# A two-layer interaction network on eight cores: the last tile's sum re-ordered, the warm-up split in two, first weights asked for earlier, slab 1 turned two steps later

## The chip, the cores and the metric

The kernel runs on the eight cores of one Trainium2 chip. The batch of 1024 rows is split, 128 rows to a core; every core runs the same program on its own rows, and nothing passes between cores. The metric is the device time of one execution in microseconds, which is that of the slowest core.

## The reference

Each batch row has 32 fields, and each field looks up a vector of 32 numbers in a table of its own. With `x0[b, h, d]` for these vectors, two layers of a compressed interaction network follow, and a small MLP:

```python
def _cin_forward(inputs, filters):         # filters: [1, 32*32, 128] and [1, 32*128, 128]
    x0 = inputs
    prev = inputs
    outs = []
    for W in filters:
        z = jnp.einsum('bhd,bmd->bhmd', x0, prev)
        b, h, m, d = z.shape
        z = z.reshape(b, h * m, d)
        cur = jax.nn.relu(jnp.einsum('bpd,pn->bnd', z, W[0]))
        prev = cur
        outs.append(cur)
    return jnp.sum(jnp.concatenate(outs, axis=1), axis=-1)
...
h = jnp.concatenate([z, dense_ctx], axis=1)          # 256 + 16 columns
h = jnp.maximum(h @ W_top1 + b_top1, 0.0)            # 512
h = jnp.maximum(h @ W_top2 + b_top2, 0.0)            # 256
y = h @ W_top3
```

## The kernel before, in words

**Slabs, tiles, steps.** A core's 128 rows are cut into 8 slabs of 16 rows; a slab has 16 x 32 = 512 columns (row, d). The columns of a slab are cut into 4 tiles of 128, so that there are 32 tiles, numbered 0 to 31. Layer 2 of a tile is done in 8 steps of 4 fields each, 32 steps to a slab, 256 in all. In `layer2` (L980 to L982) a step is three matmuls of 128x512 into one of 6 PSUM banks: high half of layer 1's output with the high half of the weights W1, high with low, low with high. The product with x0, which the reference does ahead of the matmul, is done behind it: every bank is multiplied by a column of x0 per field, on ScalarE (`multiply`, L626, steps marked A) or on VectorE (`multiply_add`, L802, steps marked D, which adds into the tile's first product). `FIRST_ROLES`, `ROLES` and `LAST_ROLES` say which steps are A and which D. A bank is free again when its step has been multiplied: step s waits for step s - 6.

**Sums of a tile.** The products of a tile are added on GpSimd: most tiles by a DMA that accumulates (`add_slots`, L544) and then `add_rest` (L553, L557), the last two without the DMA. `fold` (L530, L535) then halves 512 columns to 256 and to 128. `add_tile` (L822, L825) on VectorE applies the ReLU and adds the tile to its group's sum. Tile 30 is summed by `add_product` (L519, L523) and `fold` on GpSimd. Tile 31 is summed by `fold_last` on VectorE: two additions (L836) for the products 1 to 3, two halvings (L839, L842); its product 0 is added by TensorE against the identity (L1036), and TensorE adds the folded rest as well (L1040). After `add_tile` of tiles 30 and 31, `sum_layer2` (L992), the MLP's first layer (L1022), its second (L1060) and its third (L1066) follow.

**The start.** SyncE asks for the ids (L472), waits for them, asks for `folds` and `tails` (the weights of layer 1, L474, L475), waits for the gathers of the first half of slab 0, asks for the first of four pieces of W1 (`read_w1`, L437, 512 KB each), waits for the second half, and asks for the other three pieces, `last_folds` (L481) and `small` (L482). GpSimd adds the table offsets to the ids (L574), issues four gathers (L503, two for each half of slab 0) and adds the two halves of `folds` to `w0` (L581). VectorE, in `turn_half`, transposes a half (`transpose_twice`, L722) and makes its pair products (`multiply_columns`, L740, five instructions); TensorE transposes these (`transpose_columns`, L931); ScalarE and VectorE copy them out of PSUM (`copy_pairs`, L640, and `copy_first_pairs`, L744); TensorE does layer 1 of the half (`first_layer1`, L941). ScalarE's `finish_first` (L645, L646) and VectorE's `split_first` (L769) make its output ready. W1 is split into a high half by ScalarE (`round_w1`, L606, one call for each of 8 steps) and a low half by VectorE (`low_w1`, L703). `W1_HIGH` and `W1_LOW` say where in their engine's order these calls stand. TensorE begins with `WARM_UP` transposes of the identity (L997), which compute nothing that is used.

**Slab 1** is made in the same way as slab 0, but in one piece and between the steps of slab 0; `EARLY_LEAD[1]` says how many steps ahead of slab 1's first step (step 32) each part stands in the order of its engine: "x0" and "multiply" on VectorE, "copy" on ScalarE, "transpose" and "layer 1" (L951) on TensorE. The later slabs take their shifted fields from memory instead: SyncE writes the gathered rows out (L445), reads windows of them (L456, L459), and VectorE multiplies them (`multiply_pairs`, L751). Their layer 1 is L959.

All engines run their instructions in the order written, with semaphores between them.

Of the kernel before, what the change touches and what calls it, by code (L numbers as in the profile page):

```python
# [7 lines left out]
P = 128  # L8
# [4 lines left out]
ALU = mybir.AluOpType  # L13
# [80 lines left out]
def sums_before(tile):  # L94
# [13 lines left out]
    1: LEAD | {"x0": [28], "multiply": [28, 27, 26, 25, 24], "copy": [26, 24, 22, 20, 18],  # L108
               "transpose": [24, 22, 20, 18, 16], "layer 1": [14, 13, 12, 11, 10], "finish": [7], "low": [6],
# [9 lines left out]
WARM_UP = 38  # L119
# [9 lines left out]
W1_HIGH = [0, 2, 6]  # L129
# [120 lines left out]
def build_program(nc, dense_t, ids_t, table, folds_in, tails_in, last_folds_in, w1_in, small_in,  # L250
                  top1_in, top1_d_in, top2_in, out):
    ctx = ExitStack()
    with ctx:
# [180 lines left out]
        def _(sp):  # L434
# [38 lines left out]
            sp.wait_ge(ids_loaded, 16)  # L473
# [3 lines left out]
            read_w1(0)  # L477
            sp.wait_ge(gathered_half[1], 16 * HALF_GATHERS)
            for i in range(1, W1_PIECES):
                read_w1(i)  # L480
# [20 lines left out]
        def _(pool):  # L501
# [59 lines left out]
            def add_up_last():  # L561

                add_rest(BY_DMA - 1)
                for i in range(additions(BY_DMA)):
                    add_product(BY_DMA, i)
                for i in range(2):
                    fold(BY_DMA, i)
# [131 lines left out]
        def _(dve):  # L699
# [106 lines left out]
            def add_tile(tile):  # L806

                group = group_of(tile)
                first = tile == 0 or group_of(tile - 1) < group
                last = tile == LAST_TILE or group_of(tile + 1) > group  # L810
                so_far = acc2_ps
                to = acc2[:, group % 2, :] if last or tile == LAST_TILE - 1 else acc2_ps
                if tile == LAST_TILE:
                    dve.wait_ge(last_summed, 1)
                    cur2_tile = layer1_ps[:, 0:UNITS]
                    so_far = to
                else:
                    dve.wait_ge(folds_done, 2 * (tile + 1))
                    cur2_tile = cur2[:, tile % 2, :]
                if first:  # L820
                    wait(dve, sum2_done, group)
                    nc.vector.tensor_scalar(to, cur2_tile, 0.0, None, ALU.max).then_inc(acc2_added, 1)  # L822
                else:
                    dve.wait_ge(acc2_added, tile)
                    nc.vector.scalar_tensor_tensor(to, cur2_tile, 0.0, so_far, ALU.max, ALU.add).then_inc(acc2_added, 1)  # L825

            def fold_last():

                added = part[:, LAST_TILE % 2, :]
                mine = [prod[:, LAST_TILE % PROD_TILES, a, :] for a in range(len(a_steps(LAST_TILE)))]  # L830
                dve.wait_ge(folds_done, 2 * (LAST_TILE - 2) + 1)
                dve.wait_ge(prods_done, prods_before(ALL_TILES))
                for i, more in enumerate(mine[2:]):
                    if i > 0:
                        dve.wait_ge(last_added, i)
                    nc.vector.tensor_tensor(added, mine[1] if i == 0 else added, more, ALU.add).then_inc(last_added, 1)  # L836
                dve.wait_ge(last_added, len(mine) - 2)
                dve.wait_ge(folds_done, 2 * LAST_TILE)
                nc.vector.tensor_tensor(folded[:], added[:, 0:2 * UNITS], added[:, 2 * UNITS:],  # L839
                                        ALU.add).then_inc(last_folded, 1)  # L840
                dve.wait_ge(last_folded, 1)
                nc.vector.tensor_tensor(cur2[:, LAST_TILE % 2, :], folded[:, 0:UNITS], folded[:, UNITS:],  # L842
                                        ALU.add).then_inc(last_folded, 1)
# [9 lines left out]

            turn_half(0)
# [4 lines left out]
            for k in range(W1_LOW[0]):  # L859
                low_w1(k)  # L860
# [52 lines left out]
        def _(pe):  # L913
# [82 lines left out]
            for _ in range(WARM_UP):  # L996
                nc.tensor.transpose(sums_ps[:, 0:P], ident[:], ident[:])  # L997
# [121 lines left out]
```

## Time and profile before

| | us |
|---|---|
| median of three runs | 247.55 (247.52 to 249.2) |
| the profiled execution, its own time | 247.98 |
| span of its slowest core (5), first to last instruction | 246.2 |
| spans of the eight cores | 242.5 to 246.2 |
| TensorE busy on core 5 | 234.7 (95%) |
| VectorE, ScalarE, GpSimd busy on core 5 | 190.0, 176.3, 166.6 |

The profile follows one execution. The time that counts is that of the slowest core, so a stall matters on the core where it ends last, and only if it reaches the end. TensorE's busy time includes overlap of pipelined matmuls. A bracket at the end of a timeline row gives the idle time of that engine just before it, and what ended it.

### The profile page before, as it was taken

How to read it: one execution, taken by the hardware profiler on the slowest of the kernel's cores; microseconds unless marked ns; L12 is line 12 of the kernel's file. 1: busy time of each engine (PE TensorE's matmuls, PEld its weight loads, DVE VectorE, ACT ScalarE, POOL GpSimd, SP SyncE). 2: the span in 40 equal slices, each digit the busy share in tenths (PEclk: the TensorE clock that was granted, in tenths of full speed). 3: DMA queues.
4: the chain of work that ended last, by engine and by line, in shares of the span. 5: the costliest groups of instructions: out<-in, count | busy, mean ns of one | idle time of the engine just before them, and what ended most of it. 6: DMA issues, size and time to landing. Idle time of an engine off the chain costs nothing.

```text
span 246.2 us, 3851 instructions; the slowest of 8 cores (242.5 to 246.2 us)
## 1 busy us (share of the span) xinstructions
PE 234.7 (95%) x1002; PEld 181.1 (74%) x1002; DVE 190.0 (77%) x588; ACT 176.3 (72%) x611; POOL 166.6 (68%) x178
## 2 busy tenths in 40 slices
PE   7896799999997999999999999999999999999976
PEld 7774575777785777877788678877887788888865
DVE  0776974799589996989696979899877658789930
ACT  2259694696699568995899669966997689886511
POOL 5645429488986989588969883857666755777800
PEclk9999999999999999999999999999999999999967
DMA  3384169279677354996596467964444443544000
GB/s 87 100 206 114 19 113 245 76 145 262 154 172 217 75 107 91 187 288 180 109 238 149 91 116 147 235 149 85 88 85 87 85 85 75 100 85 87 3 0 0
DMA packets 13672, 30.36 MB, mean 123 GB/s; under 512 B 2273, under 2 KB 4354, under 8 KB 13650
## 3 DMA queue, kind: packets, MB, share of 16 engines
q0 software_dynamic: 5344, 16.26, 35.7%
q1 hardware_dynamic: 8306, 13.86, 20.2%
q8 instruction: 8, 0.13, 0.2%
q14 instruction: 14, 0.11, 0.2%
HBM read 13.59 MB, written 0.79 MB: 58 GB/s over the span
## 4 chain that ended last, share of the span: by engine, by line
PE 79%; DVE 8%; issue 6%; DMA 3%; ACT 2%; SPq 0%
PE mix L980 22%; PE mix L981 21%; PE mix L982 21%; PE layer_ps L959 8%; DVE prod L802 4%; DMA prod<-in_w 2%; PE layer_ps L951 2%; PE mix L1022 1%; DVE w_lo L703 1%; ACT prod L626 1%; PE mix L1060 1%; DVE pairs L751 1%; PE layer_ps L931 1%; DVE part L836 1%; DMA ids_sb<-in_ids_t 1%
## 5 line engine op out<-in xcount | busy, mean ns | idle before, releaser
L626 ACT ACTIVATE prod<-mix,x 128x128 f32<-128x128 f32 x420 | 116.5, 387 | 31.1 <-PE mix L982 29.6
L980 PE MATMUL mix<-w_hi,cur_hi 128*128 128x512 f32 x256 | 113.1, 442 | 3.4 <-DVE prod L802 1.4
L802 DVE SCALAR_TENSOR_TENSOR prod<-mix,x,prod 128x128 f32<-128x128 f32 x348 | 95.2, 342 | 23.5 <-ACT prod L626 17.6
L982 PE MATMUL mix<-w_hi,cur_lo 128*128 128x512 f32 x256 | 100.2, 391 | 0.0
L981 PE MATMUL mix<-w_lo,cur_hi 128*128 128x512 f32 x256 | 100.2, 391 | 0.0
L980 PEld LDWEIGHTS mix<-w_hi,cur_hi 128*128 128x128 f32 x256 | 48.1, 188 | 21.9 <-issue 7.9
L981 PEld LDWEIGHTS mix<-w_lo,cur_hi 128*128 128x128 f32 x256 | 48.2, 188 | 15.2 <-issue 6.7
L982 PEld LDWEIGHTS mix<-w_hi,cur_lo 128*128 128x128 f32 x256 | 48.0, 188 | 10.5
L544 POOL DMA_DIRECT2D prod<-prod x30 | 28.1, 936 | 39.3 <-DVE prod L802 33.1
L553 POOL TENSOR_TENSOR part<-prod 128x512 f32<-128x512 f32 x30 | 48.1, 1603 | 3.7 <-DMA prod<-prod 3.7
L626 ACT ACTIVATE prod<-mix,x_twice 128x128 f32<-128x128 f32 x144 | 40.0, 400 | 9.7 <-PE mix L982 9.2
L503 POOL DMA_INDIRECT land<-in_table,idx x32 | 34.6, 1080 | 13.1 <-DVE turning L740 3.4
L802 DVE SCALAR_TENSOR_TENSOR prod<-mix,x_twice,prod 128x128 f32<-128x128 f32 x112 | 31.1, 341 | 9.9 <-PE mix L982 5.5
L530 POOL TENSOR_TENSOR folded<-part 128x256 f32<-128x256 f32 x31 | 25.2, 814 | 4.4
L751 DVE TENSOR_TENSOR pairs<-window,base 128x512 f32<-128x512 f32 x24 | 26.3, 1097 | 0.9 <-DMA window<-fields_scratch 0.9
L959 PE MATMUL layer_ps<-pairs,w 128*128 128x512 f32 x48 | 24.5, 590 | 0.0
L557 POOL TENSOR_TENSOR part<-part,prod 128x512 f32<-128x512 f32 x14 | 19.7, 1404 | 2.0
L535 POOL TENSOR_TENSOR cur<-folded 128x128 f32<-128x128 f32 x31 | 14.9, 482 | 2.4
L959 PEld LDWEIGHTS layer_ps<-pairs,w 128*128 128x128 f32 x48 | 9.0, 188 | 2.1
L997 PE MATMUL sums_ps<-ident 128*128 128x128 f32 x38 | 7.2, 380 | 1.5 <-POOL ident L571 1.5
L640 ACT ACTIVATE pairs<-mix 128x256 f32<-128x256 f32 (+1 forms) x6 | 2.2, 384 | 8.7 <-PE mix L931 8.5
L997 PEld LDWEIGHTS sums_ps<-ident 128*128 128x128 f32 x38 | 7.0, 207 | 1.5 <-POOL ident L571 1.5
(81 smaller groups left out, 133.6 us busy)
## 6 DMA issues: line engine op xcount, KB each, us to landing
prod<-prod POOLq DMA_DIRECT2D x30, 512.0 KB
window<-fields_scratch SPq DMA_DIRECT2D x24, 256.0 KB, 5.3
prod<-in_w SPq DMA_DIRECT2D x4, 512.0 KB, 7.0
base<-fields_scratch SPq DMA_DIRECT2D x6, 256.0 KB, 3.5
top<-in_top SPq DMA_DIRECT2D x2, 512.0 KB, 7.7
fields_scratch<-land SPq DMA_DIRECT2D x12, 64.0 KB
base_last<-fields_scratch SPq DMA_DIRECT2D x9, 64.0 KB, 3.3
window_last<-fields_scratch SPq DMA_DIRECT2D x9, 64.0 KB, 3.0
```

What stands on the lines that cost most here:

```text
L503: nc.gpsimd.indirect_dma_start(out=land[:, g, :], out_offset=None, in_=table, in_offset=bass.IndirectOffsetOnAxis(ap=idx[:, g:g + 1].bitca ...
L530: nc.gpsimd.tensor_tensor(folded[:], part[:, tile % 2, 0:2 * UNITS], part[:, tile % 2, 2 * UNITS:], ALU.add).then_inc(folds_done, 1)
L544: nc.gpsimd.dma_start(slots[:, 0:half], slots[:, half:], accum_op=ALU.add).then_inc(slots_added[tile % 2], 16)
L553: nc.gpsimd.tensor_tensor(total, mine[0], mine[1], ALU.add).then_inc(sums_done, 1)
L557: nc.gpsimd.tensor_tensor(total, total, more, ALU.add).then_inc(sums_done, 1)
L626: op = nc.scalar.activation(prod[:, tile % PROD_TILES, i, cols], mix[(n * STEPS + s) % MIX_BANKS][:, cols], ACT.Copy, scale=scale_of(n, j, h))
L751: nc.vector.tensor_tensor(by_tile(pairs[:, n % 2, i, :]), by_row(window[:, n % 2, i, :]), by_row(base[:, n % 2, :]), ALU.mult).then_inc(pa ...
L802: nc.vector.scalar_tensor_tensor(so_far, mix[(n * STEPS + s) % MIX_BANKS][:, cols], scale_of(n, j, h), so_far, ALU.mult, ALU.add).then_inc ...
L959: nc.tensor.matmul(layer1_ps[:], filter0(t), pairs[:, n % 2, t, :], start=(t == 0), stop=False)
L980: nc.tensor.matmul(bank[:], hi, w1_hi[:, cols], start=True, stop=False)
L981: nc.tensor.matmul(bank[:], hi, w1_lo[:, cols], start=False, stop=False)
L982: nc.tensor.matmul(bank[:], lo, w1_hi[:, cols], start=False, stop=True).then_inc(mix_done, 1)
```

## The change

It has four parts.

1. SyncE asks for W1's first piece and for `folds` and `tails` straight behind the ids, without the wait for the ids; W1's second piece is asked for where the first was, and the last two behind the second half's gathers. ScalarE rounds steps 0 and 1 of W1 ahead of the first copies, steps 2 and 3 ahead of `finish_first(0)`, 4 and 5 ahead of `finish_first(1)`. VectorE makes the low half of steps 0 and 1 ahead of `turn_half(0)`; they stood behind `turn_half(1)`.
2. The warm-up has 40 transposes, then a wait for the first half's gathers, then 6 more.
3. Slab 1's transposition and first pair product move from step 4 to step 5, the later products from steps 5 to 8 to steps 7 to 13, and the copies, transposes and layer 1 matmuls by one or two steps.
4. GpSimd adds products 1 and 2 of tile 31 between the two additions of tile 30, and no longer folds tile 30. VectorE adds product 3 of tile 31, folds tile 31, and then folds tile 30.

```diff
 EARLY_LEAD = {
-    1: LEAD | {"x0": [28], "multiply": [28, 27, 26, 25, 24], "copy": [26, 24, 22, 20, 18],
-               "transpose": [24, 22, 20, 18, 16], "layer 1": [14, 13, 12, 11, 10], "finish": [7], "low": [6],
+    1: LEAD | {"x0": [27], "multiply": [27, 25, 23, 21, 19], "copy": [24, 22, 20, 18, 16],
+               "transpose": [22, 20, 18, 17, 15], "layer 1": [13, 12, 11, 10, 9], "finish": [7], "low": [6],
...
-WARM_UP = 38
+WARM_UP = [40, 6]
...
-W1_HIGH = [0, 2, 6]
+W1_HIGH = [2, 4, 6]
...
             sp.dma_start(ids_sb[:], ids_t).then_inc(ids_loaded, 16)
-            sp.wait_ge(ids_loaded, 16)
+            read_w1(0)
             sp.dma_start(folds[:], folds_in).then_inc(fold_loaded, 16)
             sp.dma_start(tails[:], tails_in).then_inc(fold_loaded, 16)
             sp.wait_ge(gathered_half[0], 16 * HALF_GATHERS)
-            read_w1(0)
+            read_w1(1)
             sp.wait_ge(gathered_half[1], 16 * HALF_GATHERS)
-            for i in range(1, W1_PIECES):
+            for i in range(2, W1_PIECES):
                 read_w1(i)
...
             def add_up_last():
                 add_rest(BY_DMA - 1)
-                for i in range(additions(BY_DMA)):
+                add_product(BY_DMA, 0)
+                pool.wait_ge(folds_done, 2 * (LAST_TILE - 2) + 1)
+                pool.wait_ge(prods_done, prods_before(LAST_TILE) + 3)
+                mine = [prod[:, LAST_TILE % PROD_TILES, a, :] for a in range(1, 3)]
+                nc.gpsimd.tensor_tensor(part[:, LAST_TILE % 2, :], mine[0], mine[1], ALU.add).then_inc(last_added, 1)
+                for i in range(1, additions(BY_DMA)):
                     add_product(BY_DMA, i)
-                for i in range(2):
-                    fold(BY_DMA, i)
...
-                    dve.wait_ge(folds_done, 2 * (tile + 1))
+                    if tile == BY_DMA:
+                        dve.wait_ge(last_folded, 4)
+                    else:
+                        dve.wait_ge(folds_done, 2 * (tile + 1))
...
-            def fold_last():
-
-                added = part[:, LAST_TILE % 2, :]
-                mine = [prod[:, LAST_TILE % PROD_TILES, a, :] for a in range(len(a_steps(LAST_TILE)))]
-                dve.wait_ge(folds_done, 2 * (LAST_TILE - 2) + 1)
-                dve.wait_ge(prods_done, prods_before(ALL_TILES))
-                for i, more in enumerate(mine[2:]):
-                    if i > 0:
-                        dve.wait_ge(last_added, i)
-                    nc.vector.tensor_tensor(added, mine[1] if i == 0 else added, more, ALU.add).then_inc(last_added, 1)
-                dve.wait_ge(last_added, len(mine) - 2)
-                dve.wait_ge(folds_done, 2 * LAST_TILE)
+            def fold_down(tile, so_far):
+
+                added = part[:, tile % 2, :]
+                wait(dve, last_folded, so_far)
                 nc.vector.tensor_tensor(folded[:], added[:, 0:2 * UNITS], added[:, 2 * UNITS:],
                                         ALU.add).then_inc(last_folded, 1)
-                dve.wait_ge(last_folded, 1)
-                nc.vector.tensor_tensor(cur2[:, LAST_TILE % 2, :], folded[:, 0:UNITS], folded[:, UNITS:],
+                dve.wait_ge(last_folded, so_far + 1)
+                nc.vector.tensor_tensor(cur2[:, tile % 2, :], folded[:, 0:UNITS], folded[:, UNITS:],
                                         ALU.add).then_inc(last_folded, 1)
+
+            def fold_last():
+
+                added = part[:, LAST_TILE % 2, :]
+                last = len(a_steps(LAST_TILE)) - 1
+                dve.wait_ge(prods_done, prods_before(ALL_TILES))
+                dve.wait_ge(last_added, 1)
+                nc.vector.tensor_tensor(added, added, prod[:, LAST_TILE % PROD_TILES, last, :], ALU.add).then_inc(last_added, 1)
+                dve.wait_ge(last_added, 2)
+                dve.wait_ge(folds_done, 2 * BY_DMA)
+                fold_down(LAST_TILE, 0)
+                dve.wait_ge(sums_done, sums_before(BY_DMA + 1))
+                fold_down(BY_DMA, 2)
...
+            for k in range(W1_LOW[0]):
+                low_w1(k)
             turn_half(0)
...
             turn_half(1)
-            for k in range(W1_LOW[0]):
-                low_w1(k)
             copy_half(1)
...
-            for _ in range(WARM_UP):
-                nc.tensor.transpose(sums_ps[:, 0:P], ident[:], ident[:])
+            for stage, count in enumerate(WARM_UP):
+                wait(pe, gathered_half[0], 16 * HALF_GATHERS * stage)
+                for _ in range(count):
+                    nc.tensor.transpose(sums_ps[:, 0:P], ident[:], ident[:])
```

## Rows read from the trace of the kernel before

**Rows 1.** First line of the page

```profile
span 246.2 us, 3851 instructions; the slowest of 8 cores (242.5 to 246.2 us)
```

**Rows 2.** Stretches, core 5: us; PE, PEld, DVE, ACT, POOL busy; PEclk; DMA share; GB/s

```profile
18.00:27.00 9.00, 5.75 (x23) 3.75 (x21) 6.62 (x19) 6.87 (x22) 5.63 (x5) 1.00 0.38 96
...
100.00:230.00 130.00, 130.00 (x549) 101.81 (x548) 108.42 (x354) 105.51 (x378) 93.15 (x101) 1.00 0.60 128
230.00:247.00 17.00, 12.53 (x61) 10.15 (x59) 6.24 (x17) 2.87 (x10) 3.40 (x4) 0.78 0.01 1
```

**Rows 3.** Timeline of core 5, TensorE at the start: start us, us, instruction

```profile
1.54 7.22 PE L997 MATMUL sums_ps<-ident 128*128 128x128 f32 x38 [1.54 <-POOL ident L571]
9.81 1.66 PE L931 MATMUL mix<-ident,turning 128*128 128x128 f32 x10 [1.05 <-DVE turning L740]
...
13.75 1.31 PE L931 MATMUL mix<-ident,turning 128*128 128x128 f32 x10
...
27.09 0.65 PE L931 MATMUL layer_ps<-ident,turning 128*128 128x128 f32 x4 [1.45 <-DVE turning L740]
```

**Rows 4.** Timeline of core 5, first pair product on VectorE beside GpSimd

```profile
7.74 2.02 DVE L740 TENSOR_TENSOR turning<-x_twice 128x256 f32<-128x256 f32 x1
8.18 1.28 POOL L581 TENSOR_TENSOR w<-folds 128x512 f32<-128x512 f32 x1
```

**Rows 5.** Timeline of core 5, ScalarE at the start

```profile
18.93 1.16 ACT L606 ACTIVATE w_hi<-prod 128x512 fp32r<-128x512 f32 x2 [1.42 <-DMA prod<-in_w]
...
20.52 1.14 ACT L626 ACTIVATE prod<-mix,x_twice 128x128 f32<-128x128 f32 x4
...
27.78 0.60 ACT L640 ACTIVATE pairs<-layer_ps 128x512 f32<-128x512 f32 x1 [1.98 <-PE layer_ps L931]
```

**Rows 6.** Timeline of cores 5, 6, 0 (two rows), 5, 0: L951, L751, L1022

```profile
36.85 1.02 PE L951 MATMUL layer_ps<-pairs,w 128*128 128x512 f32 x2
35.34 1.02 PE L951 MATMUL layer_ps<-pairs,w 128*128 128x512 f32 x2
37.00 1.02 PE L951 MATMUL layer_ps<-pairs,w 128*128 128x512 f32 x2
45.96 0.69 DVE L751 TENSOR_TENSOR pairs<-window,base 128x512 f32<-128x512 f32 x1 [1.42 <-DMA window<-fields_scratch]
230.78 0.39 PE L1022 MATMUL mix<-sum,top 128*128 128x128 f32 x2
231.50 0.39 PE L1022 MATMUL mix<-sum,top 128*128 128x128 f32 x2
```

**Rows 7.** Timeline of core 5, low half of W1 beside a gather; gathers by tile

```profile
23.24 1.28 DVE L703 TENSOR_TENSOR w_lo<-prod,w_hi 128x512 fp32r<-128x512 f32 x2
23.68 1.67 POOL L503 DMA_INDIRECT land<-in_table,idx  x1 [2.05 <-PE mix L982]
...
L503 POOL DMA_INDIRECT land<-in_table,idx x5: 941/952/1191, 3.3 to 11.1; - x5
```

**Rows 8.** Timeline of core 5, the last two tiles

```profile
230.70 1.27 POOL L523 TENSOR_TENSOR part<-part,prod 128x512 f32<-128x512 f32 x1
...
232.11 0.72 POOL L530 TENSOR_TENSOR folded<-part 128x256 f32<-128x256 f32 x1
232.22 1.17 DVE L836 TENSOR_TENSOR part<-prod 128x512 f32<-128x512 f32 x1
...
234.28 0.42 DVE L839 TENSOR_TENSOR folded<-part 128x256 f32<-128x256 f32 x1
...
235.61 0.29 DVE L825 SCALAR_TENSOR_TENSOR acc<-layer_ps,acc 128x128 f32<-128x128 f32 x1 [0.38 <-PE layer_ps L1040]
```

**Rows 9.** Line L437 on core 0: the four pieces of W1, issue to landing

```profile
DMA to landing us min/median/max: 3.6/6.8/9.2
```

**Rows 10.** Timeline of cores 5 and 1: the MLP's second layer

```profile
239.59 3.55 PE L1060 MATMUL mix<-h,top 128*128 128x128 f32 x16
237.46 2.02 PE L1060 MATMUL mix<-h,top 128*128 128x128 f32 x16
```

More of the change, by code:

```diff
@@ L825, in add_tile @@
                     nc.vector.scalar_tensor_tensor(to, cur2_tile, 0.0, so_far, ALU.max, ALU.add).then_inc(acc2_added, 1)
+            def fold_down(tile, so_far):
+                added = part[:, tile % 2, :]
+                wait(dve, last_folded, so_far)
+                nc.vector.tensor_tensor(folded[:], added[:, 0:2 * UNITS], added[:, 2 * UNITS:],
+                                        ALU.add).then_inc(last_folded, 1)
+                dve.wait_ge(last_folded, so_far + 1)
+                nc.vector.tensor_tensor(cur2[:, tile % 2, :], folded[:, 0:UNITS], folded[:, UNITS:],
+                                        ALU.add).then_inc(last_folded, 1)
             def fold_last():
                 added = part[:, LAST_TILE % 2, :]
-                mine = [prod[:, LAST_TILE % PROD_TILES, a, :] for a in range(len(a_steps(LAST_TILE)))]
-                dve.wait_ge(folds_done, 2 * (LAST_TILE - 2) + 1)
+                last = len(a_steps(LAST_TILE)) - 1
                 dve.wait_ge(prods_done, prods_before(ALL_TILES))
-                for i, more in enumerate(mine[2:]):
-                    if i > 0:
-                        dve.wait_ge(last_added, i)
-                    nc.vector.tensor_tensor(added, mine[1] if i == 0 else added, more, ALU.add).then_inc(last_added, 1)
-                dve.wait_ge(last_added, len(mine) - 2)
-                dve.wait_ge(folds_done, 2 * LAST_TILE)
-                nc.vector.tensor_tensor(folded[:], added[:, 0:2 * UNITS], added[:, 2 * UNITS:],
-                                        ALU.add).then_inc(last_folded, 1)
-                dve.wait_ge(last_folded, 1)
-                nc.vector.tensor_tensor(cur2[:, LAST_TILE % 2, :], folded[:, 0:UNITS], folded[:, UNITS:],
-                                        ALU.add).then_inc(last_folded, 1)
+                dve.wait_ge(last_added, 1)
[5 more added lines that the diff above has]
+                fold_down(BY_DMA, 2)
             def turn_half(half):
```

## The prediction, made blind

> **What bounds the kernel now.** I read the first line of the page, then the stretches of core 5, which is the slowest, and then the timeline at both ends. The span is 246.2 us [rows 1]; the profiled execution took 247.98, so 1.78 lie around the span, and it is 0.43 above the median of 247.55. From 100 to 230 us TensorE is busy all the time: 130.00 us hold 549 matmuls, 0.237 each, so a layer 2 step of three costs 0.71 [rows 2]. What another engine does there costs nothing. TensorE stands still in two places: from 18 to 27 us it is busy for 5.75 of 9.00, and behind 230 us it waits for the last tile and then runs with a mean granted clock of 0.78 [rows 2].
>
> That the start reaches the end can be seen on two cores. Layer 1 of slab 1 begins at 36.85 on core 5 and at 37.00 on core 0, the MLP's first matmuls at 230.78 and 231.50: 193.93 and 194.50 us later, against a spread of starts down to 35.34 on core 6 [rows 6]. A us lost or won before L951 is still there at 230. Core 0's extra 0.57 is read below.
>
> The start of TensorE's real work is 9.81, and it waited for L740 [rows 3]. VectorE had begun that L740 at 7.74, but it took 2.02; GpSimd's L581 ran from 8.18 to 9.46, and L740 ended 0.30 behind it [rows 4]. So the lower limit of the start is GpSimd's chain of ids, gathers and L581. After that W1 comes late: ScalarE waits 1.42 for a piece before its rounding at 18.93, and only then, at 20.52, multiplies step 0 [rows 5]. Then it waits 1.98 more, at 27.78, for slab 1's first transpose, which itself waited 1.45 for VectorE [rows 3, 5].
>
> **W1 asked for earlier, and its rounding moved.** Piece 0 is asked for ahead of the gathers and not behind their landing, so the later pieces take each the place of the one before. The two rounds that ScalarE does at 18.93, behind a wait for DMA, are then of a piece that has been there for some time; `finish_first(1)` follows layer 1 of the second half directly. That matmul group begins where the second L931 ends (13.75 + 1.31 = 15.06) and takes some 2.5 us, as layer 1 of the first half does between the two L931 groups (9.81 + 1.66 = 11.47 to 13.75, 2.3) [rows 3]; I put its end at 17.5. Step 0 takes about 0.9 with its pipeline, so ScalarE multiplies it at 18.4 instead of 20.52: 2.1 us earlier. VectorE's low halves of steps 0 and 1 (1.28 for two [rows 7]) leave the place behind `turn_half(1)`.
>
> **Slab 1 turned later.** The copy of its first transpose now stands behind the multiplies of steps 7 and 8, so ScalarE's idle 1.98 has work in it, and so has TensorE's 1.45 (steps 8 and 9 go first). What is late next is ScalarE itself. From 18.4 it has ten multiplies (steps 0, 2, 4, 5, 7, 8, 10, 12, 14, 16) at 1.14, two rounds at 0.58, one of W0 (0.5, an estimate from these), and five copies at 0.60 [rows 5]: 11.4 + 1.16 + 0.5 + 3.0 = 16.1 us, to 34.5, and I allow 0.3 for its gaps: L951 at 34.8 instead of 36.85. By then TensorE has done 19 steps and not 18, since layer 1 stands one step later: (36.85 - 34.8) + 0.71 = 2.76 us won on core 5. On core 6, which starts at 35.34, it is 35.34 - 34.8 + 0.71 = 1.25. The cores come out nearly level, at what ScalarE can do.
>
> **What it costs at the start.** VectorE's two low halves now stand ahead of `turn_half(0)`. If piece 0 lands in time they are hidden, since L740 was held until 9.46 anyway [rows 4]. But they fall beside GpSimd's gathers. A gather takes 0.95 alone and took 1.67 beside two low halves, 0.72 more [rows 7]; L581 stands behind the gathers, and TensorE behind L581. I take 0.3 of 0 to 0.8, since only one or two gathers can meet them. By the Trainium skill's page "SBUF — State Buffer" (Who interferes with whom) a VectorE operation with two inputs in SBUF contends with a GpSimd operation that reads SBUF, while descriptor generation needs only the write side, which the page calls inferred; by that the gathers would lose nothing and the sum below would be 0.3 lower. The trace of the row above speaks against it, so I keep the 0.3.
>
> **Warm-up.** It ended at 1.54 + 7.22 = 8.76. Eight more transposes cost, at the pace of the second L931 group (1.31/10 = 0.13), 1.05: they end at 9.81, just when the first L931 started [rows 3]. At the warm-up's mean (7.22/38 = 0.19) it would be 10.28, 0.47 late. I count nothing, as the slip above would cover it; bounds -0.1 and +0.5. What it does for the clock at the start I count at nothing, too: core 5 has 1.00 from 18 us on [rows 2].
>
> **The last tile.** Before: VectorE's first addition (L836) began at 232.22 beside GpSimd's L530 (232.11 to 232.83) and took 1.17, so it ended 0.56 behind it; the second addition, the foldings and the last addition of tile 31 (L825) follow at 234.28 and 235.61 [rows 8]. After: GpSimd's new addition takes L523's place (230.70 to 231.97), tile 30's second addition comes behind it (232.05 to 233.32). VectorE's one addition meets it at 232.22 and ends at 233.32 + 0.56 = 233.88. Four foldings follow, two of 0.42 and two of about 0.29 (as L825, of the same size [rows 8]), with 0.05 between each: 1.6, to 235.5, then tile 30's `add_tile`, 0.33, so that L825 of tile 31 starts at 235.8 instead of 235.61. One addition less is paid for by two foldings more on the same engine: +0.2. Bounds: -0.4, if the addition gets in ahead of GpSimd and nothing holds the foldings; +0.5, if GpSimd holds both. TensorE's L1040 comes earlier, but L825 has to wait for tile 30 now.
>
> **Sum.** -2.76 + 0.3 + 0 + 0.2 = -2.3 on core 5: 247.98 - 2.3 = 245.7. The median lies 0.43 below the profiled execution, but part of that is which core ends last, and the tail's clock differs from core to core [rows 10], and with all cores starting nearly level the one that ends last has a slow tail almost always. I take half of it: **245.5 us**. Since 1% of 247.55 is 2.48 (about what a measurement can tell), this is just inside no change.
>
> **Rivals.**
> *Given back in slab 0 (chance 0.22).* Slab 2's windows are read from memory, and VectorE waits for them. Core 0 waited 1.42 at 45.96, and it is the core that lost 0.57 between L951 and L1022 [rows 6]. Slab 2's last gather waits for step 7, so the windows come earlier by less than VectorE gets there: VectorE gains the 2.76 and one layer 1 matmul group besides. If the wait grows by 1.5 beyond core 0's and each us of it counts, 1.5 of the 2.5 is given back: 247.0. For it: core 0. Against: the wait moves work on VectorE, which has a few steps of PSUM banks in hand.
> *Slower: W1's first piece comes too late for VectorE (0.10).* `low_w1(0)` now stands ahead of `turn_half(0)`. The piece is asked for at about 1.25 (an estimate: behind the ids, ahead of TensorE's 1.54); core 0's four pieces took 3.6, 6.8 (median) and 9.2 us to land [rows 9]. After it lands come two rounds and the low halves, 1.9 in all (0.58 and 1.28 [rows 5, 7]), then transposes and the first L740, about 0.75: TensorE begins at 7.5, 10.7 or 13.1. The first is hidden, the second costs 0.9, the third 3.3: 245.7 + 3.3 = 249.0. It ends above before from 9.5 us on, 8.2 us after the request. For it: folds and W1, 1 MB, now go at once. Against: at that time nothing else but the gathers is on the way, as for the quickest piece. By the skill's page "DMA: Bandwidth & Descriptors" (Issuing engines are not separate DMA queues) DMAs from SyncE and GpSimd run on the same engines and interleave, so the gathers too would land later; this belongs to the same rival.
> *Faster (0.08).* The last core keeps the full clock to the end: L1060 takes 2.02 as on core 1 and not 3.55 [rows 10], about 1.5 less there and some 1 less in L1022 (an estimate): 243.0. Against it: the mean clock of 0.78 on the slowest core.
> *Forecast (0.60):* 244.3 to 246.7 by the bounds of the slip, the warm-up and the tail.
>
> **How the numbers follow.** The likeliest is 245.5. Faster by over 1% (below 245.07): the lower part of the forecast, 0.25, and the clock, 0.08: 0.33. Slower by over 1% (above 250.03): the far end of the slower rival and of the tail, 0.05. Within 1%: 0.62. The range, 243.6 to 248.3, leaves out the full clock's lower half below and the slower rival's upper part above.
>
> **What would show it.** Right: TensorE's first L931 at 9.8 to 10.3; no wait for `w_lo` at steps 4 to 7; ScalarE's first multiply near 18.5 on all cores; L951 near 35; L836 once, held until GpSimd's second addition ends; L825 of tile 31 some 5.1 us behind the start of GpSimd's new addition (4.9 before); spans of the cores closer together. Wrong: L931 later than 10.5, with L703 ahead of it; waits above 2 us at L751, and L951 to L1022 longer than 194; a tail shortened by more than 0.4; a ScalarE that waits for W1 at its third pair of rounds.

## The result, and the profile after

The changed kernel takes 246.06 us (median of 16 runs, 245.55 to 248.2) where the kernel before takes 248.37 beside it, also in 16 runs. Ratios, intervals and mean spans are taken from the fast runs alone; a few runs in which the cores of a die had a lower clock (273.29 is one, of the kernel before) stand in the medians only. The ratio is 0.9925, 95% interval 0.9906 to 0.9945; the two medians alone would give 0.9907. By the ratio that is 0.75% faster, inside "within 1%", and the time is 0.56 above the 245.5 forecast. The profiled execution took 245.87; its span is 243.8 on core 7, so 2.07 lie around it (1.78 before).

This difference is in all runs, and spans have to be read with it: the time less the span of the slowest core is 2.05 to 2.11 in the median in every kernel that has part 4 of the change, and 1.84 to 1.86 in those that lack it (the kernel before, e3, e11). Of a difference of spans between a kernel of one kind and one of the other, some 0.25 is not time.

The line numbers have moved: L942 is L931 of the kernel before, L952 L941, L962 L951, L993 L982, L1035 L1022, L584 L581, L609 L606, L629 L626, L706 L703, L743 L740, L754 L751 and L831 L825. Page and stretches of core 7, the slowest (columns as in [rows 2]):

```profile
span 243.8 us, 3867 instructions; the slowest of 8 cores (240.0 to 243.8 us)
...
18.00:27.00 9.00, 8.81 (x40) 6.69 (x40) 7.96 (x22) 8.86 (x32) 5.61 (x5) 1.00 0.11 23
100.00:228.00 128.00, 128.00 (x539) 100.13 (x538) 106.40 (x350) 103.54 (x370) 93.24 (x100) 1.00 0.60 127
228.00:244.00 16.00, 12.19 (x60) 10.03 (x58) 6.30 (x18) 2.79 (x9) 2.93 (x3) 0.79 0.00 1
```

The hole from 18 to 27 us is closed: TensorE is busy for 8.81 of 9.00, 5.75 before [rows 2]. In the middle a step still costs 0.71 (128.00 / 539 x 3). The end is what it was, with a granted clock of 0.79.

Timeline of core 0 at the start (idle time in brackets), to set beside [rows 3 to 5]:

```profile
7.28 1.15 ACT L609 ACTIVATE w_hi<-prod 128x512 fp32r<-128x512 f32 x2 [5.25 <-DMA prod<-in_w]
7.32 0.94 POOL L503 DMA_INDIRECT land<-in_table,idx  x1 [0.30 <-issue]
7.95 1.29 DVE L706 TENSOR_TENSOR w_lo<-prod,w_hi 128x512 fp32r<-128x512 f32 x2 [7.95 <-issue]
8.90 1.47 POOL L584 TENSOR_TENSOR w<-folds 128x512 f32<-128x512 f32 x1 [0.64 <-DMA tails<-in_tails]
9.61 1.04 DVE L743 TENSOR_TENSOR turning<-x_twice 128x256 f32<-128x256 f32 x1
10.71 1.55 PE L942 MATMUL mix<-ident,turning 128*128 128x128 f32 x9 [0.61 <-DVE turning L743]
...
19.30 1.14 ACT L629 ACTIVATE prod<-mix,x_twice 128x128 f32<-128x128 f32 x4 [0.23 <-PE mix L993]
...
22.36 4.29 ACT L629 ACTIVATE prod<-mix,x_twice 128x128 f32<-128x128 f32 x16
25.81 0.66 PE L942 MATMUL layer_ps<-ident,turning 128*128 128x128 f32 x4 [0.18 <-issue]
26.66 0.69 ACT L643 ACTIVATE pairs<-layer_ps 128x512 f32<-128x512 f32 x1
...
33.38 1.15 ACT L629 ACTIVATE prod<-mix,x_twice 128x128 f32<-128x128 f32 x4 [0.69 <-PE mix L993]
...
35.02 1.12 PE L962 MATMUL layer_ps<-pairs,w 128*128 128x512 f32 x2
43.10 0.69 DVE L754 TENSOR_TENSOR pairs<-window,base 128x512 f32<-128x512 f32 x1 [1.99 <-DMA window<-fields_scratch]
...
228.65 0.39 PE L1035 MATMUL mix<-sum,top 128*128 128x128 f32 x2
```

TensorE's real work starts at 10.71 here and not at 9.81 as on core 5 before: later. Over the eight cores it is 10.12 to 10.86, mean 10.48, against 9.57 to 9.91, mean 9.79. ScalarE's first multiply follows 8.58 to 8.61 behind it on every core. The waits of 1.45 and 1.98 at slab 1's first transpose and copy are gone (0.18 and none), and layer 1 of slab 1 stands 15.71 to 15.73 behind the first multiply, 16.33 on core 5 before. So L962 starts at 34.43 to 35.16 (35.34 to 37.00 before), with one step more done. The wait for slab 2's windows is now on every core, 1.53 to 2.23, and L962 to L1035 takes 193.38 to 193.87.

Timeline of core 7, the last two tiles [rows 8]:

```profile
228.43 1.28 POOL L568 TENSOR_TENSOR part<-prod 128x512 f32<-128x512 f32 x1
229.66 1.27 POOL L523 TENSOR_TENSOR part<-part,prod 128x512 f32<-128x512 f32 x1
230.06 1.42 DVE L849 TENSOR_TENSOR part<-part,prod 128x512 f32<-128x512 f32 x1
231.51 0.43 DVE L837 TENSOR_TENSOR folded<-part 128x256 f32<-128x256 f32 x1
...
233.54 0.29 DVE L831 SCALAR_TENSOR_TENSOR acc<-layer_ps,acc 128x128 f32<-128x128 f32 x1
233.89 0.61 PE L1003 MATMUL sums_ps<-small,acc 128*128 128x16 f32 x2 [1.08 <-DVE acc L831]
...
237.63 3.39 PE L1073 MATMUL mix<-h,top 128*128 128x128 f32 x16
```

L831 of tile 31 comes 5.11 behind the start of GpSimd's new addition (5.1 was forecast), and 4.92 to 5.02 behind the MLP's first matmul (4.83 to 5.14 before).

Core 5 before against core 7 after: L951/L962 comes 2.10 earlier, the middle is 0.06 shorter, the tail to L825/L831 0.09 longer, and the rest of TensorE's work 0.03 shorter: 2.1, which is the difference of the two profiled times. What follows TensorE's last matmul is 0.3 shorter in the span, and as much longer outside it, as said above. All of the gain is in the first 36 us.

### The profile page after: what moved, and what is told of

It is laid out like the page before. It is cut to its first block, busy times and chain, and to the rows that moved or that the text cites. A ratio compares the mean times of both kernels' runs of the same rounds, so it can differ in the third digit from the quotient of the medians.

```text
span 243.8 us, 3867 instructions; the slowest of 8 cores (240.0 to 243.8 us)
## 1 busy us (share of the span) xinstructions
PE 235.1 (96%) x1010; PEld 180.8 (74%) x1010; DVE 189.4 (78%) x589; ACT 176.4 (72%) x611; POOL 167.1 (69%) x177
## 4 chain that ended last, share of the span: by engine, by line
PE 82%; DVE 10%; DMA 2%; issue 2%; ACT 2%; SPq 0%; DVEq 0%
PE mix L991 22%; PE mix L992 21%; PE mix L993 21%; PE layer_ps L970 8%; DVE prod L805 5%; DMA prod<-in_w 2%; PE layer_ps L962 2%; DVE pairs L754 1%; PE mix L1073 1%; ACT prod L629 1%; PE mix L1035 1%; DVE turning L743 1%; PE mix L942 1%; PE sums_ps L952 1%; PE layer_ps L952 1%
## 5 line engine op out<-in xcount | busy, mean ns | idle before, releaser
L629 ACT ACTIVATE prod<-mix,x 128x128 f32<-128x128 f32 x420 | 116.5, 387 | 31.2 <-PE mix L993 30.0
L993 PE MATMUL mix<-w_hi,cur_lo 128*128 128x512 f32 x256 | 100.2, 391 | 0.0
L993 PEld LDWEIGHTS mix<-w_hi,cur_lo 128*128 128x128 f32 x256 | 48.0, 188 | 10.5
L544 POOL DMA_DIRECT2D prod<-prod x30 | 28.2, 940 | 35.4 <-DVE prod L805 23.6
L629 ACT ACTIVATE prod<-mix,x_twice 128x128 f32<-128x128 f32 x144 | 40.0, 405 | 11.0 <-PE mix L993 10.5
L754 DVE TENSOR_TENSOR pairs<-window,base 128x512 f32<-128x512 f32 x24 | 26.4, 1098 | 2.9 <-DMA window<-fields_scratch 2.9
L530 POOL TENSOR_TENSOR folded<-part 128x256 f32<-128x256 f32 x30 | 23.7, 790 | 4.2
L557 POOL TENSOR_TENSOR part<-part,prod 128x512 f32<-128x512 f32 x14 | 20.3, 1448 | 2.0
L706 DVE TENSOR_TENSOR w_lo<-prod,w_hi 128x512 fp32r<-128x512 f32 x8 | 5.2, 685 | 8.0 <-ACT w_hi L609 8.0
L609 ACT ACTIVATE w_hi<-prod 128x512 fp32r<-128x512 f32 x8 | 4.8, 630 | 5.8 <-DMA prod<-in_w 5.8
```

Source lines behind the costliest of these rows:

```text
L530: nc.gpsimd.tensor_tensor(folded[:], part[:, tile % 2, 0:2 * UNITS], part[:, tile % 2, 2 * UNITS:], ALU.add).then_inc(folds_done, 1)
L544: nc.gpsimd.dma_start(slots[:, 0:half], slots[:, half:], accum_op=ALU.add).then_inc(slots_added[tile % 2], 16)
L557: nc.gpsimd.tensor_tensor(total, total, more, ALU.add).then_inc(sums_done, 1)
L629: op = nc.scalar.activation(prod[:, tile % PROD_TILES, i, cols], mix[(n * STEPS + s) % MIX_BANKS][:, cols], ACT.Copy, scale=scale_of(n, j, h))
L754: nc.vector.tensor_tensor(by_tile(pairs[:, n % 2, i, :]), by_row(window[:, n % 2, i, :]), by_row(base[:, n % 2, :]), ALU.mult).then_inc(pa ...
L993: nc.tensor.matmul(bank[:], lo, w1_hi[:, cols], start=False, stop=True).then_inc(mix_done, 1)
```

## The experiments

Each run was measured beside new runs of the kernel before; these differ from one such set to the next, so ratios are compared. "Mean span" is the mean over all cores of the runs: 244.09 for the kernel before (70 runs), 242.40 for the changed one. It moves less by chance than the time, which is that of the slowest of eight cores: its standard error is 0.03 to 0.17 for one kernel. But between the four sets the mean span of the kernel before itself goes from 243.90 to 244.21, so that differences of 0.3 between kernels of different sets are not told apart. Of the 1.69 that the whole change makes, 0.25 is not time: 1.4 for the mean core.

**e1, low halves back.**

```diff
-            for k in range(W1_LOW[0]):
-                low_w1(k)
             turn_half(0)
...
             turn_half(1)
+            for k in range(W1_LOW[0]):
+                low_w1(k)
```

> The changed kernel, but VectorE's low halves of steps 0 and 1 stand behind turn_half(1) again, as before the change; W1 is still asked for early. Theory (the low halves ahead of turn_half(0) delay L743, beside them the gathers and L584, and so TensorE's start): the first L942 falls from 10.1 to 10.9 back to 9.6 to 9.9, ScalarE's first multiply comes 0.3 to 0.6 earlier than 18.7 to 19.4, slab 1's layer 1 starts 0.3 to 0.6 earlier than 34.4 to 35.2, and the time is 0.3 to 0.6 us below the changed kernel's 246.1. Rival A (the 1.3 us of low halves are owed in either place): behind turn_half(1) they hold back copy_half(1) and with it layer 1 of the second half, so the first multiply stays where it is and the time is within 0.2 us of 246.1. Rival B (the start is set by the gathers and the folds, not by VectorE): the first L942 stays at 10.1 to 10.9.

245.82, ratio 0.9904 (0.9872 to 0.9937), mean span 242.16. The first L942 is at 9.83 to 10.82, mean 10.27: a third of the slip is back, so the theory's place is right and its size wrong. GpSimd on cores 4 and 5:

```profile
8.40 1.29 POOL L584 TENSOR_TENSOR w<-folds 128x512 f32<-128x512 f32 x1
...
9.22 1.26 POOL L584 TENSOR_TENSOR w<-folds 128x512 f32<-128x512 f32 x1 [1.11 <-DMA tails<-in_tails]
```

L584 takes 1.26 to 1.29 again, as L581 did before; beside the low halves and what follows them on VectorE it had taken up to 1.61. But it still waits for `tails`, up to 1.11. In nearly all cores of these profiles the first L942 starts 0.35 behind the end of L584; where the gathers land too late for that, it follows VectorE. And what was won is in part lost further on, on core 0 at the windows:

```profile
34.70 1.12 PE L962 MATMUL layer_ps<-pairs,w 128*128 128x512 f32 x2
43.80 0.69 DVE L754 TENSOR_TENSOR pairs<-window,base 128x512 f32<-128x512 f32 x1 [3.01 <-DMA window<-fields_scratch]
229.28 0.39 PE L1035 MATMUL mix<-sum,top 128*128 128x128 f32 x2
```

On core 5 it is lost ahead of that: the granted clock falls there behind an idle of 1.89, and the first multiply comes at 20.97.

**e2, slab 1's leads of before** (`EARLY_LEAD[1]` as on the minus lines of the change).

> The changed kernel with slab 1's leads of before (first copy behind step 6, layer 1 from step 18), and nothing else undone. Theory (about half of the gain is slab 1's later turning, which puts ScalarE's multiplies of steps 7 and 8 in the place of its wait): ScalarE waits 1 to 2 us for slab 1's first transpose again, L962 starts 0.8 to 1.5 us later than in the changed kernel when one step of 0.71 is allowed for, and the time is 246.9 to 247.6. Rival (with W1 early the place of slab 1's work does not matter, since ScalarE's amount of work sets layer 1's start): within 0.3 us of 246.1, and no wait above 0.5 at ScalarE's first copy of slab 1.

247.74, ratio 0.9989 (0.9960 to 1.0018), mean span 243.38. The theory, and a little more than it said: without slab 1's place the other three parts together give nothing that can be measured in the time. For the mean core they give 0.6 (244.21 for the kernel before beside it, less the 0.25). ScalarE on core 2 waits again, for a transpose that itself waits 1.55:

```profile
25.64 0.60 ACT L643 ACTIVATE pairs<-layer_ps 128x512 f32<-128x512 f32 x1 [1.92 <-PE layer_ps L942]
```

**e3, the tail of before** (`add_up_last`, `add_tile` and `fold_last` as on the minus lines).

> The changed kernel with the last two tiles' sum in the order of before. Theory (one addition less on VectorE is paid for by two foldings more on the same engine): L825 of tile 31 comes 4.8 to 5.1 us behind the first of the MLP's matmuls as it did in the kernel before, against 4.92 measured in the changed kernel, and the time is within 0.3 us of 246.1. Rival (the new order shortens the end after all, since TensorE's matmul on the folded sum and VectorE's last additions no longer wait for GpSimd's foldings): undone, the time rises by 0.4 us or more.

246.07, ratio 0.9917 (0.9886 to 0.9948). L825 of tile 31 comes 4.84 to 5.28 behind the MLP's first matmul, mean 4.96, and in the changed kernel also 4.96. The new order neither costs nor gives. The mean span, 242.64, is above the changed kernel's by just the 0.25 that is not time.

**e4, one warm-up of 38** (`WARM_UP = 38`, no second stage).

> The changed kernel with one warm-up of 38 transposes and no second stage. Theory (the second stage costs and gives nothing): the first L942 starts at 10.1 to 10.9 as in the changed kernel, and the time is within 0.2 us of 246.1. Rival (with the later start TensorE would stand still for 1.3 to 2.1 us between the end of the warm-up at 8.8 and the first L942, and the granted clock falls there): one or more cores show a granted clock near 0.5 somewhere between 9 and 15 us and an L942 or L952 group some 1.5 us longer, and the time rises by 0.4 to 1.5 us.

246.56, ratio 0.9951 (0.9924 to 0.9979), mean span 242.56. The theory falls on three cores of eight (1, 3, 4), where the rival holds. Core 4: TensorE, then its stretches (the column behind the count is the granted clock):

```profile
1.54 6.30 PE L1008 MATMUL sums_ps<-ident 128*128 128x128 f32 x38 [1.54 <-POOL ident L574]
10.83 1.66 PE L942 MATMUL mix<-ident,turning 128*128 128x128 f32 x10 [2.99 <-DVE turning L743]
12.33 3.58 PE L952 MATMUL layer_ps<-pairs,w 128*128 128x256 f32 x8
...
12.00:14.00 2.00, 2.00 (x9) 0.59 1.03 404
14.00:16.00 2.00, 2.00 (x6) 0.56 1.00 246
16.00:18.00 2.00, 2.00 (x14) 1.00 0.51 137
```

After an idle 2.99 the clock falls to its lower level, 1.2 GHz, about 1.5 us after work has begun, and the eight matmuls of layer 1 take 3.58 (1.89 on core 4 of the changed kernel). On the three cores ScalarE's first multiply comes 10.12 to 10.27 behind the first L942 and not 8.59: 1.6 us. They had stood idle for 3.57, 2.50 and 2.99; the other five for 1.50 to 2.31, without a fall.

**e5, W1's asking, rounding and low halves of before** (`W1_HIGH`, SP's order and the place of `low_w1` as on the minus lines).

> The changed kernel with the asking for W1 and the folds, ScalarE's rounding and VectorE's low halves all back in the order of before; slab 1's later turning, the two-stage warm-up and the new tail stay. Theory (part 1 is worth the difference of the slowest cores' first multiplies, 20.7 against 19.4, and it costs the start 0.3 to 1.0): the gathers of the first half land near 7.3 again and not at 8.3 to 9.2, the first L942 starts at 9.6 to 9.9, ScalarE's first multiply is spread over 19.0 to 20.7 by the landing of W1, slab 1's layer 1 follows it by 15.7, and the time is 246.7 to 247.5. Rival A (what part 1 brings ScalarE it takes from TensorE's start): within 0.3 us of 246.1. Rival B (part 1 carries the gain by itself): 247.6 or more.

246.86, ratio 0.9952 (0.9920 to 0.9985), mean span 242.57: as the theory said, by the time. The first L942 is at 9.68 to 9.88 on all cores, the first multiply at 18.45 to 21.82, a wider spread than the theory's 19.0 to 20.7. Core 3, ScalarE:

```profile
17.71 1.15 ACT L609 ACTIVATE w_hi<-prod 128x512 fp32r<-128x512 f32 x2 [2.33 <-DMA prod<-in_w]
20.23 1.15 ACT L609 ACTIVATE w_hi<-prod 128x512 fp32r<-128x512 f32 x2 [1.37 <-DMA prod<-in_w]
...
21.82 1.14 ACT L629 ACTIVATE prod<-mix,x_twice 128x128 f32<-128x128 f32 x4
```

Part 1 does not move the mean span by more than chance does (0.17) but takes such cores away: the slowest core's median span is 244.75 without it and 243.9 with it.

**e11, slab 1's leads alone, in the kernel before.**

> The kernel before with slab 1's later leads and nothing else of the change. Theory (slab 1's place carries most of the gain by itself): ScalarE waits under 0.3 for slab 1's first transpose, slab 1's layer 1 starts 15.7 behind ScalarE's first multiply instead of 16.3, with one step more done, and L1022 comes 193.4 to 193.9 behind it; the first multiply stays spread over 19.0 to 20.7 by W1, with a core now and then in which the clock falls; the time is 246.5 to 247.2, some 1.0 to 1.5 below the kernel before. Rival (the parts only work together, since without the early W1 ScalarE is late anyway): within 0.5 of the kernel before.

247.52, ratio 0.9989 (0.9965 to 1.0014), mean span 243.12. By the time the rival holds. By the profile the theory's steps are all there: ScalarE's wait is gone, L951 stands 15.7 to 15.8 behind the first multiply, the middle takes 193.34 to 194.35. The mean span falls by 0.80 against the kernel before beside it (243.92), but the median of the slowest core only from 245.9 to 245.7. So for the mean core the gains add up: 0.8 here and 0.6 in e2 are the 1.4 of the whole change. In the time of the slowest core they do not: two runs without a measurable gain, and 0.75% together. A reason that fits is that on some core of a run W1 is late (here waits of 1.62 and 1.37 on core 1), so that part 3 shortens the mean core and the slowest core shows it only behind parts 1 and 2. That is not shown: in the one execution that was profiled the slowest core is 6, and not one of those with the latest first multiply (1 and 3).

**e6, slab 2's gathers earlier; e7, later** (`GATHER_AT = [0, 1, 2, 3]` and `[3, 5, 7, 9]` for `[1, 3, 5, 7]`).

> The changed kernel with slab 2's four gathers behind steps 0, 1, 2 and 3 and not 1, 3, 5 and 7. Theory (what comes back between slab 1's layer 1 and the MLP is the wait for slab 2's windows, one for one once they are used more than 7.9 us behind L962): GpSimd's last gather starts about 0.8 us earlier, the wait at L754 shrinks from 1.5 to 2.2 to 0.7 to 1.5, L962 to L1035 becomes 193.35 to 193.45 on nearly all cores instead of 193.4 to 193.9, and the time falls by 0.2 to 0.4 us. Rival A (that wait falls on PSUM banks in hand and costs nothing): L962 to L1035 and the time stay within 0.1 and 0.2 us although the wait shrinks. Rival B (the windows are held by the traffic on the way and not by the gathers): the wait at L754 does not shrink.

> The changed kernel with slab 2's four gathers behind steps 3, 5, 7 and 9. Theory (slab 2's windows are on the path one for one beyond 7.9 us behind L962): the wait at L754 grows by 0.8 to 1.2 us to 2.4 to 3.4, L962 to L1035 grows by as much, to 194.2 to 195.0, and the time rises by 0.7 to 1.2 us. Rival A (banks in hand cover it): the wait grows and L962 to L1035 stays below 194.0. Rival B (the traffic sets the landing, not the gathers): neither moves.

e6: 246.48, ratio 0.9934 (0.9902 to 0.9966). e7: 246.08, ratio 0.9921 (0.9892 to 0.9950). Core 7: GpSimd's DMA of tile 0 (L544), SyncE's write of slab 2's rows (L445), the read that waits for it (L456) and VectorE; first of the changed kernel, then of e6, then of e7:

```profile
27.13 0.99 POOL L544 DMA_DIRECT2D prod<-prod  x1 [1.72 <-DVE prod L805]
27.16 1.27 SPq L445 DMA_DIRECT2D fields_scratch<-land  x2
33.54 0.59 SPq L456 DMA_DIRECT2D base<-fields_scratch  x1
```

```profile
25.61 1.27 SPq L445 DMA_DIRECT2D fields_scratch<-land  x2
26.93 0.99 POOL L544 DMA_DIRECT2D prod<-prod  x1 [2.83 <-DVE prod L805]
29.29 0.59 SPq L456 DMA_DIRECT2D base<-fields_scratch  x1
...
40.54 0.68 DVE L754 TENSOR_TENSOR pairs<-window,base 128x512 f32<-128x512 f32 x1
```

```profile
26.91 0.99 POOL L544 DMA_DIRECT2D prod<-prod  x1 [0.56 <-DVE prod L805]
27.84 1.90 SPq L445 DMA_DIRECT2D fields_scratch<-land  x2
34.03 0.59 SPq L456 DMA_DIRECT2D base<-fields_scratch  x1
```

On this core the write is done 3.7 after its issue when it is asked for 1.3 ahead of GpSimd's 512 KB, and 6.2 to 6.4 beside or behind it. The other cores of e6, e8 and e10 agree: asked for 1.2 or more ahead (once 0.6) it took 3.3 to 4.3, within 0.2 of that transfer 6.4 to 6.6. But being ahead is not enough: in the kernel before it was asked for 0.9 to 1.1 ahead and took 6.5 to 6.9 on seven cores, 4.1 on one. What orders the two is not shown. So a gather some 1.3 earlier took the whole wait away (no wait on seven cores of e6), and a later one changed little, since the write was already slow: rival B of e7. With no wait, L962 to L1035 is 193.35 to 193.43. Where there is one, it costs what the theory said once L754 stands more than 7.85 behind L962: in e1 7.81, 8.04, 8.30, 8.61 and 9.10 go with 193.35, 193.52, 193.82, 194.14 and 194.58. Some cores, up to three in a profile, are 0.3 to 0.7 longer for another reason, which stays open (core 2 of the changed kernel, 193.77 at 7.78).

But e6's time did not fall. Core 1 of e6, ScalarE; then the instruction queue from 26 to 28 us (packets, MB, share; there is no row for 20 to 26); then that queue from 24 to 26 us on core 1 of the changed kernel:

```profile
22.26 2.23 ACT L629 ACTIVATE prod<-mix,x_twice 128x128 f32<-128x128 f32 x8
26.00 2.18 ACT L629 ACTIVATE prod<-mix,x_twice 128x128 f32<-128x128 f32 x8 [1.52 <-PE mix L993]
```

```profile
q14 instruction: 2, 0.02, 2.6%
```

```profile
q14 instruction: 1, 0.01, 1.5%
```

On cores 1 to 3 ScalarE stands still until 26.0, although the step that it is said to wait for had been in PSUM for some 1.8 us (on core 1 its last matmul ended at 24.15), and core 0 has a clock fall behind an idle 1.72. In the three kernels with early gathers (e6, e8, e10) slab 1's first copy came more than 7.6 behind the first multiply on 7 of 24 cores; in the eight other profiles with slab 1's later place, on none of 64. The instruction packets are no cause that is shown: on all seven cores the first of them begins 1.0 to 1.7 behind the end of the idle (none up to 27 us on core 1), so they may be late because ScalarE was.

**e8, low halves back and gathers early** (the edits of e1 and e6).

> Both single edits together: VectorE's low halves behind turn_half(1) as before the change, and slab 2's gathers behind steps 0 to 3; the rest as changed. Theory (the start that the first edit wins, some 0.3 us at the first L942, was eaten by the windows, and the second edit lets it through): the first L942 at 10.0 to 10.5, the wait at L754 below 1.8 on all cores, L962 to L1035 at 193.35 to 193.6, and a time 0.4 to 0.7 us below the changed kernel's 246.1. Rival (the windows are no path, and the first edit is worth what its own run showed, 0.25): 245.8.

245.85, ratio 0.9909 (0.9881 to 0.9937), mean span 241.72. No wait at L754 on any core, and 193.35 to 193.40 on seven. The profile is the theory's, the time the rival's; the mean span, 0.68 below the changed kernel's, goes with the theory.

**e9, folds and tails first, low halves back; e10, the same with early gathers.**

```diff
             sp.dma_start(ids_sb[:], ids_t).then_inc(ids_loaded, 16)
-            read_w1(0)
             sp.dma_start(folds[:], folds_in).then_inc(fold_loaded, 16)
             sp.dma_start(tails[:], tails_in).then_inc(fold_loaded, 16)
+            read_w1(0)
```

> The changed kernel with VectorE's low halves behind turn_half(1), and SP asking for folds and tails ahead of W1's piece 0 and not behind it; slab 2's gathers as changed. Theory (TensorE starts 0.35 behind the end of GpSimd's L584, and L584 is late because tails and the gathers share the 16 DMA engines with 1 MB that is asked for in front of them): with tails asked for first L584 no longer waits for them and starts at 8.2 to 8.5, the first L942 at 9.8 to 10.2, against 9.8 to 10.8 with the low halves moved alone; the gathers of the first half still land later than before the change (8 to 9 against 7.3), since the same bytes are on the way; the time is 0.0 to 0.4 us below the 245.8 of the low halves moved alone. Rival (it is the gathers' landing and their issue that hold the start, whatever the order of the big transfers): the first L942 stays where it was and the time is within 0.2 us. Worse: W1's piece 0 lands after ScalarE's copies have begun, and its rounding pushes them.

> The same with slab 2's gathers behind steps 0 to 3 as well. Theory (start and windows add): no wait or under 1 us at L754, L962 to L1035 at 193.35 to 193.5, first L942 at 9.8 to 10.2, time 245.0 to 245.6, below both kernels and below every single edit. Rival (the early gathers cost elsewhere what the windows give back: with them two of two profiles showed ScalarE held 0.4 to 1.8 us near 24 to 26 us on some cores, where its instruction queue's packets came later): the time is 245.7 to 246.5 although L962 to L1035 is at its floor, and some cores show slab 1's first copy more than 7.6 us behind the first multiply.

e9: 245.32, ratio 0.9890 (0.9837 to 0.9943), mean span 241.52. e10: 245.30, ratio 0.9895 (0.9843 to 0.9947), mean span 241.87. e9 on core 0:

```profile
8.30 1.28 POOL L584 TENSOR_TENSOR w<-folds 128x512 f32<-128x512 f32 x1
8.44 1.15 ACT L609 ACTIVATE w_hi<-prod 128x512 fp32r<-128x512 f32 x2 [6.41 <-DMA prod<-in_w]
9.93 1.34 PE L942 MATMUL mix<-ident,turning 128*128 128x128 f32 x7 [0.25 <-DVE turning L743]
```

L584 waits for nothing on any core and starts at 8.09 to 8.72; the first L942 is at 9.71 to 10.43, mean 9.98. W1's piece 0 now lands over 1 us later (its rounding starts at 8.44 here, at 7.28 in the changed kernel), which costs nothing that shows, since only ScalarE's free time before its first copy uses it. e10 adds nothing to e9. Its time lies where the theory put it, but not below e9's: there is no wait at L754 on six cores, but ScalarE stands still on two, as the rival said, and the clock falls on one. e9 has the lowest mean span of all and lies some 0.35% below the changed kernel; the intervals overlap, and the two were not measured beside one another.

## Why the prediction came out as it did

- **Start, the term of -2.76.** Mechanism right: the first multiply was put 8.6 behind TensorE's start (9.81 to 18.4) and came 8.6 behind it. From there to L962 the sum of ScalarE's work said 16.4; it is 15.72, 0.7 too much. The sum took 1.14 for a multiply, the length of a row of four; but a row's last instruction overlaps the next one, and without a gap a multiply costs 1.00 (on core 0 four of them begin at 22.36, and ScalarE's next instruction at 26.36). Ten were put at 11.4 where 10.0 would do; against that, 0.3 for gaps was too little (0.69 at 33.38 alone, waiting for TensorE). "0.71 for one step more" is 0.56 by cores without a window wait (193.94 before, 193.38 in e6).
- **Slip at the start, "I take 0.3 of 0 to 0.8".** This is the term that was mis-sized: 0.69 in the mean, up to 1.1. Its mechanism was wrong too. The gather beside the low halves took 0.94 or 0.95 on seven cores, not 1.67, and 1.26 on core 3. What delayed L584 was its wait for `tails`, up to 0.64 (0.3 in the mean), its own lengthening beside VectorE to 1.61 (0.2), and the ids: with W1's first piece asked for right behind them they landed at 2.56 to 3.01, against 2.42 to 2.66 before and 2.46 to 2.62 in e5 (0.2), and the gathers moved with them. e1 and e9 take the first two apart. By the Trainium skill's page "SBUF — State Buffer" (Who interferes with whom) the gathers would lose nothing to the low halves and a GpSimd addition would. For the addition the trace agrees (1.26 to 1.28 alone, up to 1.61 here). For the gathers it depends on the order: one that starts while a low half is running is longer (1.26 on core 3 at the start, 1.41 at 19.94 and 1.36 at 21.62 on core 7, 1.67 in [rows 7]), one already under way is not. So the row on which the 0.3 was built did not carry over, and the page does not hold for every gather.
- **Luck.** The 0.7 too much in the first line and the 0.4 too little in the second nearly cancel: L962 was put at 34.8 + 0.3 and came at 34.43 to 35.16.
- **Transfers at the start.** By the Trainium skill's page "DMA: Bandwidth & Descriptors" (Issuing engines are not separate DMA queues) DMAs of SyncE and GpSimd interleave on the same engines; it stood with the slower rival. The trace agrees with it in small: the first half's gathers land at 8.63 to 9.19, 7.08 to 8.61 before. Piece 0 itself landed in 5.1 to 6.2, between that rival's first two points, so its 3.3 did not come.
- **Warm-up, "I count nothing".** Right for the start's time, wrong for the clock: the forecast looked at core 5 from 18 us on, and the clock falls between 11 and 16. In the kernel before it had fallen on core 3 alone (0.50 from 12 to 14 us, behind an idle of 2.31), in the changed one on none. e4 puts the second stage at about 0.26% of the time, with intervals that overlap.
- **Given back in slab 0 (0.22).** The wait is on every core, as that rival said, and counts one for one beyond a point; but the point leaves most of it free. It costs 0.0 to 0.5, not 1.5.
- **Tail, +0.2.** 0.0 to 0.1. The working was right to 0.01 from GpSimd's new addition on (5.11 for 5.1).
- **From the profiled execution to the median.** The sum put the profiled execution at 245.7, and it took 245.87. The 0.2 taken off for the median went the wrong way: 247.55 was the median of three runs, and the sixteen have 248.37, above the profiled 247.98; after the change the median is 0.19 above the profiled execution. That is 0.39 of the 0.56 by which the forecast is low.
- **The slowest core.** The forecast said that the cores come out level; the spans of 242.5 to 246.2 became 240.0 to 243.8, no narrower, because the rest of TensorE's work behind L831 takes 5.35 on some cores and 8.3 on others. The slowest core has the long one in both kernels, as assumed.

## What to carry to other kernels

A stall that an engine has in the middle of a prologue is worth what the next stall behind it leaves: here filling ScalarE's wait shortens the mean core by 0.8 us, and the time shows it only together with the earlier weights and the second warm-up. Ask for what a short chain waits for (folds and tails) ahead of a big transfer that has slack (W1), even when both go at once. When lengths of rows are added up to a forecast, take the distance between starts instead, where instructions follow one another without a gap. On eight cores read an edit from the mean span too, and from the distance between two events of one core; but look first whether the time less the span is the same in both kernels.

## What the runs showed of the hardware

- TensorE's clock can fall after it has begun to work again: behind an idle of 1.39 to 3.57 the granted clock fell to 0.50 (1.2 GHz) while the new work was going on, costing some 1.6 us; other cores with up to 2.31 of idle kept it. A warm-up tied to the event that the work waits for makes the idle just ahead of that work shorter: 0.39 to 0.77, against 1.50 to 3.57 in e4.
- Two 64 KB writes take 3.3 to 4.3 to be done when they are asked for 1.2 or more ahead of GpSimd's accumulating 512 KB, and 6.3 to 6.7 beside it, 5.4 to 6.2 when 0.9 to 1.3 behind it; 0.9 to 1.1 ahead, in the kernel before, 6.5 to 6.9 on seven cores and 4.1 on one.
- ScalarE can stand still for up to 1.8 us with its input ready; the profile then names a matmul that had ended long before. What held it, and why this went with early gathers, stays open.
